# Two graph layers on one core: the node update in six chunks of unequal width, and five pieces of work in other places

## What was changed

The node update has bounds of its own, CS, with chunks of 160, 150, 190, 240, 256 and 254 nodes; the layer norm of the setup keeps its five. FIRST becomes 0, 8, 18, 30, 45, 62, and the pieces of chunk 1 may be placed from step -2 on. Mean, variance and table of a chunk stand at steps last-4, last-3 and last-2 instead of last-5, last-4 and last-3. Besides: the load of w1h is issued after the second chunk of x instead of after the first; the index copy for the last gather follows the first relu of the last full turn; the arithmetic on the ranks stands ahead of the last take_up; the feature, target and key rows of groups 0 and 1 are loaded ahead of the table windows of both. The remaining edits replace size(c) and chunk(c) by the new widths and slices.

```diff
 NCH = -(-N // NC)
 NTS = -(-N // P)
 BLK = KC + 1
+CS = [0, 160, 310, 500, 740, 996, N]
+NCC = len(CS) - 1
...
 GATES = (CI - 1) * GP
 TR = NT // 3
-FIRST = [0] + [int((NC * c - W - 12) * NE / (N * GE)) + 1 for c in range(1, NCH)] + [NG]
-assert GATES >= 2 * KC * 3 * HD and NG == CI * CU + 1 and NG % 2 == 1 and NT == 3 * TR
+FIRST = [0] + [int((CS[c] - W - 12) * NE / (N * GE)) + 1 for c in range(1, NCC)] + [NG]
...
+        def part(l, c):
+            return slice(CS[c], CS[c + 1]) if l else chunk(c)
+
+        def width(l, c):
+            return CS[c + 1] - CS[c] if l else size(c)
+
+        def tile_rows(t):
+            c, half = t // 2, (width(1, t // 2) + 1) // 2
+            return (CS[c], half) if t % 2 == 0 else (CS[c] + half, width(1, c) - half)
+
         def rows(t):
...
         def phase(g):
-            return sum(g >= f for f in FIRST[1:NCH])
+            return sum(g >= f for f in FIRST[1:NCC])
 
         PLAN = {}
-        for c in range(1, NCH):
-            first, steps = FIRST[c - 1], FIRST[c] - FIRST[c - 1]
+        for c in range(1, NCC):
+            first, last = FIRST[c - 1] if c > 1 else -2, FIRST[c]
+            room = max(last - first - 5, 1)
             work = [("nodes", 0), ("nodes", 1)] + [(kind, j) for j in range(KC) for kind in ("r", "z", "n")]
             for k, item in enumerate(work):
-                PLAN.setdefault(first + k * (steps - 5) // len(work), []).append((c,) + item)
+                PLAN.setdefault(first + k * room // len(work), []).append((c,) + item)
             for k, kind in enumerate(("mean", "var", "table")):
-                PLAN.setdefault(first + steps - 5 + k, []).append((c, kind, 0))
+                PLAN.setdefault(last - 4 + k, []).append((c, kind, 0))
...
             for c in range(NCH):
                 sp.dma_start(xT[:, :, chunk(c)], a["xT"][:, :, chunk(c)]).then_inc(x_ld[c], 16)
-                if c == 0:
+                if c == 1:
                     load(w1h[:, :, :], "w1h", w1h_loaded)
                     sp.dma_start(b1_all[:, :], a["b1"].broadcast_to([P, HD])).then_inc(w1h_loaded, 16)
...
-            def step(g, q):
+            def rows_in(g, q):
                 need(sp, e_hid, g - 1)
...
                 need(sp, e_eq, g - 1)
                 sp.dma_start(key_row[:, q, :], keys_of(g)).then_inc(e_k[q], 16)
+
+            def window_in(g, q):
                 base = sp.value_load(near_i[0:1, ds(g, 1)], min_val=0, max_val=N - 1)
...
-            for c in range(NCH):
+            def step(g, q):
+                rows_in(g, q)
+                window_in(g, q)
+
+            for c in range(NCC):
                 first, last = FIRST[c], FIRST[c + 1]
-                step(first, first % 2)
+                if c == 0:
+                    rows_in(0, 0)
+                    rows_in(1, 1)
+                    window_in(0, 0)
+                    window_in(1, 1)
+                    first += 1
+                else:
+                    step(first, first % 2)
                 first += 1
                 if first % 2:
                     step(first, 1)
...
                     relu(i, r, range(CU))
                     if r < quads:
                         index(i + 1, r)
+                    elif r == 0:
+                        s.activation(idx[:, 0, :], src0[:, (NG - 1) * GT:NG * GT], ACT.Copy).then_inc(c_idx, 1)
                     if r == 0 and not (isinstance(i, int) and i == 0):
                         strips_out(i - 1, GT * i)
...
             with act.Fori(1, CI - 1) as i:
                 turn(i)
             turn(CI - 1, 0)
-            s.activation(idx[:, 0, :], src0[:, (NG - 1) * GT:NG * GT], ACT.Copy).then_inc(c_idx, 1)
             relu(CI, 0, range(CU))
...
             def table_out(t):
                 act.wait_ge(tb[1]["mm"], t + 1)
                 need(act, tb[1][f"st{t % 2}"], 16 * (t // 2))
-                s.activation(table[1][t % 2][0:rows(t), :], banks[table_bank[1][t % 2]][0:rows(t), 0:P], ACT.Copy, scale=float(P) ** -0.5).then_inc(tb[1]["out"], 1)
+                n0, n = tile_rows(t)
+                s.activation(table[1][t % 2][0:n, :], banks[table_bank[1][t % 2]][0:n, 0:P], ACT.Copy, scale=float(P) ** -0.5).then_inc(tb[1]["out"], 1)
                 act.wait_ge(tb[1]["out"], t + 1)
-                act.dma_start(G_d[t * P:t * P + rows(t), :], table[1][t % 2][0:rows(t), :]).then_inc(tb[1][f"st{t % 2}"], 16)
+                act.dma_start(G_d[n0:n0 + n, :], table[1][t % 2][0:n, :]).then_inc(tb[1][f"st{t % 2}"], 16)
...
@@ -693,16 +721,16 @@
                     need(dve, ln[l]["norm"], c - 1)
                 else:
                     need(dve, ln[l]["norm"], c)
-                v.tensor_tensor(dev[l][c % 2][:, :, 0:size(c)], xT[:, :, chunk(c)], banks[mean_bank[l][c % 2]][:, 0:size(c)].unsqueeze(1).broadcast_to([P, KC, size(c)]),
+                v.tensor_tensor(dev[l][c % 2][:, :, 0:width(l, c)], xT[:, :, part(l, c)], banks[mean_bank[l][c % 2]][:, 0:width(l, c)].unsqueeze(1).broadcast_to([P, KC, width(l, c)]),
...
-                for c in range(NCH):
+                for c in range(NCC):
                     own = slice(FIRST[c], FIRST[c + 1])
-                    v.tensor_scalar(near_f[:, own], base_f[:, own], float(NC * (c + 1) - W if c + 1 < NCH else N), None, ALU.min)
+                    v.tensor_scalar(near_f[:, own], base_f[:, own], float(CS[c + 1] - W if c + 1 < NCC else N), None, ALU.min)
...
             dve.wait_ge(c_oh, GT * CI + 1)
             dve.wait_ge(c_deg, CI)
             v.tensor_copy(oh_sum[:, :, :], oh[:, 0, :, :]).then_inc(c_sum, 1)
-            take_up(CI)
             dve.wait_ge(t_rank, NG)
             link(v.tensor_scalar(rank[:, :], rank[:, :], 0.5, None, ALU.is_lt))
             link(v.tensor_scalar(src_f[:, :], src_f[:, :], trash[:, :], None, ALU.subtract))
@@ -876,6 +903,7 @@
             v.tensor_scalar(src_f[:, :], src_f[:, :], trash[:, :], None, ALU.add)
             link(v.tensor_scalar(rank[:, :], rank[:, :], trash[:, :], None, ALU.add))
             dve.sem_inc(placed, 1)
+            take_up(CI)
             dve.wait_ge(c_acc, CI + 1)
...
             def reset_part(c, j):
-                n, r, cnd = KC * c + j, gate[0][:, 0:size(c)], cand[0][:, 0:size(c)]
+                n, r, cnd = KC * c + j, gate[0][:, 0:width(1, c)], cand[0][:, 0:width(1, c)]
                 dve.wait_ge(d_sig, n + 1)
                 dve.wait_ge(d_n, n + 1)
-                v.scalar_tensor_tensor(cnd, banks[6][:, NC:NC + size(c)], b_hh[:, 2 * KC + j:2 * KC + j + 1], r, ALU.add, ALU.mult).then_inc(d_step, 1)
+                v.scalar_tensor_tensor(cnd, banks[6][:, NC:NC + width(1, c)], b_hh[:, 2 * KC + j:2 * KC + j + 1], r, ALU.add, ALU.mult).then_inc(d_step, 1)
                 dve.wait_ge(d_step, 5 * n + 1)
-                v.tensor_tensor(cnd, cnd, banks[6][:, 0:size(c)], ALU.add).then_inc(d_t, 1)
+                v.tensor_tensor(cnd, cnd, banks[6][:, 0:width(1, c)], ALU.add).then_inc(d_t, 1)
...
             def table_tile(l, t):
-                bank, nodes = banks[table_bank[l][t % 2]], slice(t * P, t * P + rows(t))
+                bank = banks[table_bank[l][t % 2]]
+                n0, n = tile_rows(t) if l else (t * P, rows(t))
+                nodes = slice(n0, n0 + n)
                 pe.wait_ge(ln[l]["norm"], t // 2 + 1)
                 if l == 0:
                     need(pe, tb[l]["out"], t - 1)
@@ -1108,9 +1138,9 @@
                     pe.wait_ge(ln[l]["dev"], t // 2 + 1)
                 for k in range(KC):
                     if l == 0:
-                        last = mm(bank[0:rows(t), :], hT[:, k, nodes], w1h[:, k, :], start=(k == 0), stop=(k == KC - 1))
+                        last = mm(bank[0:n, :], hT[:, k, nodes], w1h[:, k, :], start=(k == 0), stop=(k == KC - 1))
                     else:
-                        last = mm(bank[0:rows(t), k * F:(k + 1) * F], hT[:, k, nodes], w_in[:, min(k, 1), :], start=True, stop=True)
+                        last = mm(bank[0:n, k * F:(k + 1) * F], hT[:, k, nodes], w_in[:, min(k, 1), :], start=True, stop=True)
                 last.then_inc(tb[l]["mm"], 1)
...
             def candidate_sums(c, j):
                 need(pe, d_t, KC * c + j)
-                gate_sum(banks[6][:, NC:NC + size(c)], whh, 2, j, hT[:, :, chunk(c)], True, True)
-                gate_sum(banks[6][:, 0:size(c)], wih, 2, j, aggT[:, 0:KC, chunk(c)], True, True).then_inc(d_n, 1)
-
```

More of the change, by code:

```diff
@@ L32 @@
 TR = NT // 3
-FIRST = [0] + [int((NC * c - W - 12) * NE / (N * GE)) + 1 for c in range(1, NCH)] + [NG]
-assert GATES >= 2 * KC * 3 * HD and NG == CI * CU + 1 and NG % 2 == 1 and NT == 3 * TR
+FIRST = [0] + [int((CS[c] - W - 12) * NE / (N * GE)) + 1 for c in range(1, NCC)] + [NG]
+assert GATES >= 2 * KC * 3 * HD and max(b - a for a, b in zip(CS, CS[1:])) <= NC and NG == CI * CU + 1 and NG % 2 == 1 and NT == 3 * TR
 def need(engine, semaphore, value):
@@ L482, in square @@
                 need(act, ln[l]["var"], c - 1 + l)
```

(56 more changed lines are left out.)

## The program it belongs to

```python
h = relu(layernorm(x))
# layer 0
m = relu(concat([h[src], edge_attr_128]) @ W1.T + b1) @ W2.T + b2
agg = segment_sum(m, dst)
gi, gh = agg @ W_ih.T + b_ih, h @ W_hh.T + b_hh
r, z = sigmoid(gi_r + gh_r), sigmoid(gi_z + gh_z)
n = tanh(gi_n + r * gh_n)
x = x + h + batchnorm((1 - z) * n + z * h)
# layer 1
h = relu(layernorm(x))
s, v = (h[:, :128] @ w_s)[dst], (h[:, 128:] by w_v)[dst]
W = (ssp(f @ W1 + b1) @ W2 + b2) * edge_weight
agg = segment_sum(products of s, v, y and W, src)
out = x + outputs(agg)
```

## The kernel as it stood

| what | before |
|---|---|
| device time, median of three | 1292.23 us |
| profiled execution: its time / its span | 1289.66 / 1287.7 us |
| TensorE matmul busy | 1097.2 us (85%) |
| VectorE busy | 880.1 us (68%) |
| GpSimd busy | 831.3 us (65%) |
| ScalarE busy | 547.7 us (43%) |
| scatter to the accumulators (L452), from two of three buffers: count, mean | 216, 1573 ns |

### Profiler output for the unedited kernel

One profiled execution on the slowest core, in us unless ns is written; L12 is line 12 of the kernel. 1 busy time (PEld: TensorE's weight loads), 2 busy tenths in 40 slices (PEclk: granted clock), 3 DMA queues, 4 the chain that ended last, 5 costly groups with the idle time before them and its releaser, 6 DMA issues. The chain is left out here.

```text
span 1287.7 us, 23338 instructions
## 1 busy us (share of the span) xinstructions
PE 1097.2 (85%) x6032; PEld 673.2 (52%) x6032; DVE 880.1 (68%) x2408; ACT 547.7 (43%) x1136; POOL 831.3 (65%) x656
## 2 busy tenths in 40 slices
PE   6979999999999995976997999799979997877616
PEld 4523333333334332764885687567756874444315
DVE  6757788888878883134677677766776887666415
ACT  2124555555545552012564256525552574333203
POOL 2057777777777761001677788887778888888830
PEclk9989999999999996986998799879987997556559
DMA  7469899889898882002676677777667777777673
GB/s 246 187 213 307 297 301 307 291 310 300 292 314 291 302 290 77 1 1 43 92 98 91 100 111 103 106 106 103 99 98 107 113 108 107 112 113 108 82 174 107
DMA packets 193927, 212.69 MB, mean 165 GB/s; under 512 B 40068, under 2 KB 166534, under 8 KB 193084
## 3 DMA queue, kind: packets, MB, share of 16 engines
q0 software_dynamic: 72576, 127.44, 46.9%
q1 hardware_dynamic: 118860, 82.14, 22.5%
q10 hardware_dynamic: 2416, 2.18, 0.6%
HBM read 157.47 MB, written 54.18 MB: 164 GB/s over the span
## 5 line engine op out<-in xcount | busy, mean ns | idle before, releaser
L452 POOL DMA_INDIRECT acc_d<-slots,idx x216 | 339.7, 1573 | 193.6 <-ACT slots L599 120.1
L417 POOL DMA_INDIRECT slots<-P_d,idx x324 | 312.6, 965 | 175.2 <-issue 103.1
L513 ACT ACTIVATE slots<-slots 128x512 f32<-128x512 f32 x324 | 198.9, 630 | 211.6 <-DVE slots L827 211.4
L1289 PE MATMUL bank<-slots 128*128 128x256 f32 x648 | 228.1, 485 | 63.1 <-DVE slots L984 47.7
L827 DVE TENSOR_TENSOR slots<-slots,quad 128x512 f32<-128x512 f32 x324 | 207.4, 680 | 65.2 <-DMA slots<-P_d,idx 63.8
L1289 PEld LDWEIGHTS bank<-slots 128*128 128x128 f32 x648 | 139.5, 233 | 114.0 <-DVE slots L984 64.5
L452 POOL DMA_INDIRECT acc_d<-edges,idx x108 | 171.6, 1589 | 37.7 <-issue 24.7
L1148 PE MATMUL quad<-w1e,ea 128*128 128x512 f32 x328 | 153.6, 611 | 12.7 <-DVE slots L827 6.6
L1148 PE MATMUL quad<-w1e,w 128*128 128x512 f32 x320 | 148.4, 606 | 2.7 <-DVE slots L827 2.7
L1225 PE MATMUL bank<-hT,big 128*128 128x256 f32 (+1 forms) x480 | 112.5, 377 | 1.8 <-DVE aggT L914 1.8
L1225 PE MATMUL bank<-aggT,big 128*128 128x256 f32 (+1 forms) x480 | 110.9, 373 | 0.0
(11 more groups left out here) (184 smaller groups left out, 1482.7 us busy)
## 6 DMA issues: line engine op xcount, KB each, us to landing
key_row<-keys_d SPq DMA_DIRECT2D x162, 128.0 KB
ea<-eaT_in SPq DMA_DIRECT2D x41, 256.0 KB
w<-eaT_in SPq DMA_DIRECT2D x40, 256.0 KB
big<-gates_in SPq DMA_DIRECT2D x19, 328.0 KB, 6.7
acc_d<-aggT SPq DMA_DIRECT2D x4, 1408.0 KB, 9.3
slots<-P_d,idx POOLq DMA_INDIRECT x324, 6.1
w1h<-dst_d SPq DMA_DIRECT2D x324, 8.0 KB
w1h<-G_d SPq DMA_DIRECT2D x324, 16.0 KB
```

The costliest lines, as they stand in the source:

```text
L417: gp.indirect_dma_start(slots[:, CU * r + u, :], None, P_d[:, :], bass.IndirectOffsetOnAxis(ap=idx[:, r, u:u + 1], axis=0)).then_inc(gathe ...
L452: gp.indirect_dma_start(acc_d[j], bass.IndirectOffsetOnAxis(ap=idx[:, q, j:j + 1], axis=0), sums[q][:, j, :], None, compute_op=ALU.add).th ...
L513: s.activation(slots[:, CU * r + u, :], slots[:, CU * r + u, :], ACT.Relu).then_inc(c_relu, 1)
L1289: last = mm(banks[4][:, (j % 2) * MSG:(j % 2 + 1) * MSG], eq[q][:, j, :], msg[q][:, j, :], start=True, stop=True)
```

## A guess before measuring

The prediction took a serial chain ahead of the pipeline and GpSimd's 7.5 us a group inside it as the bounds. 37 us saved ahead less 18 us lost inside gave 19 us faster, 1273 us, between 1258 and 1285.

## On the chip

The kernel now needs 1.5% more time.

The changed kernel takes 1310.86 us (median of four, 1310.22 to 1319.67) beside 1293.02 us for the one before on the same chip: a ratio of 1.015 over all runs, with a 95% interval of 1.0111 to 1.0188 (the two medians alone give 1.014). It is 18 us slower, and the forecast of 1273 us, between 1258 and 1285, did not hold. The profiled execution took 1319.67 us and is the longest of the four, 9 us over the median.

A forecast was written before the change was run, and what follows sets the result against it.

The forecast's parts named there:

- the chain ahead of the pipeline: Ahead of the pipeline all work is serial, so shortening it shortens the kernel; chunk 0's update at 160 nodes saves 24 us.
- the small moves: Ahead of the pipeline: last gather's index copy 5 us, rank arithmetic 2, later w1h load 4, early rows for groups 0 and 1 2.
- the sum of 37 us ahead of the pipeline: Total saving forecast before the pipeline: 24 us from chunk 0's narrower update plus terms of 5, 2, 4 and 2 us.
- the mechanism of the loss: In the pipeline, GpSimd's floor is 7.5 us a group, while steps packed with node matmuls take TensorE about 10 us.
- the extra loss at 18 us: In the pipeline, packed steps exceed GpSimd's floor; buffers that GpSimd drains absorb part, leaving 18 us lost.
- slower outcome: Packed steps of chunks 1 to 4 and the later table hardly absorbed: 45 us of loss, 1300 us, chance 0.04.
- The late table: At chunk boundaries, the later table, if hardly absorbed, costs a few us each, within the 45 us loss of the slower outcome.

## Afterwards

### Why the prediction was wrong

The main cause: the new widths crowd the node update into too few steps of a pipeline that GpSimd already fills. With the old widths put back and all else kept, the kernel took 1276.8 us (ratio 0.9882 to before) instead of 1310.9 (1.015). With the old widths and their pieces squeezed into 7 steps a chunk, instead of 11 or 12, it took 1324.8 us: 48 us for packing alone.

Three words are needed. A step is what TensorE does for one of the 81 groups, with the pieces of node update (two batches of matmuls each) that stand behind it; a packed step has two or three pieces, a light step none or one. The floor is the 7.43 us from one group's first scatter to the next when GpSimd does not wait. The excess is what the 80 distances hold above it.

- Right: the chain ahead of the pipeline. The prediction took 24 us off the update of chunk 0, and the trace shows 70.1 us become 46.4. The wait of 5.4 us for the last gather is gone, the setup's first table matmul stands 4.9 us earlier, and the wait between the last sums and the node update is 2 us shorter. With the old widths and the old steps of the table, which leaves the small moves and the earlier start of chunk 1, the kernel took 1273.85 us, 1.2% or some 16 us less than before; the prediction had 13 us for the small moves.
- Partly wrong: the sum of 37 us ahead of the pipeline. The first scatter came 27.7 us earlier in the profiled execution, the longest of its kernel, and 31 to 36 us earlier in the three variants that keep the new widths (with the table one step earlier, with the rows of two groups ahead of the windows, with the pieces over one step more). The node update there starts 7.7 us earlier, since the edge loop took some of the setup's gain back; in the six variants with the same loop it starts 11 to 14 us earlier. And chunk 1's pieces at the very first steps stretch the start: from the first table matmul behind chunk 0 to the first scatter it is 22.5 us instead of 18.9.
- Right: the mechanism of the loss. GpSimd's floor is 7.43 us a group (7.5 in the prediction), and packed steps exceed it: 9.4 us with two pieces of 240 nodes, 9.85 with two of 256. The prediction had about 10, from 52 us of TensorE for 256 nodes; 24 batches of 1.73 us and one of 8.95 make 50.5. It was too short for the steps of three pieces of 190 nodes, which took 10.7 us and, where a piece waited for a sigmoid, 12.6.
- Wrong, and this is the step that failed: "part is absorbed by the buffers that GpSimd drains, and I put the extra loss at 18 us". The extra loss was 57 us in the profiled executions (excess of 89.8 us over the floor, against 32.6 before), and some 46 us by the medians. The packed steps were not absorbed, as three steps of chunk 2 show, by TensorE's first sums of a group and GpSimd's first scatter of it:

```profile
662.05 1.03 PE L1319 MATMUL bank<-slots 128*128 128x256 f32 x4
...
664.48 1.55 POOL L478 DMA_INDIRECT acc_d<-slots,idx  x1 [6.03 <-issue]
...
672.72 1.03 PE L1319 MATMUL bank<-slots 128*128 128x256 f32 x4
...
675.14 1.55 POOL L478 DMA_INDIRECT acc_d<-slots,idx  x1 [3.53 <-issue]
...
685.31 1.03 PE L1319 MATMUL bank<-slots 128*128 128x256 f32 x4
...
687.74 1.55 POOL L478 DMA_INDIRECT acc_d<-edges,idx  x1 [5.34 <-ACT edges L627]
```

  TensorE's steps are 10.67 and 12.59 us long, and the scatters follow each other by 10.66 and 12.60. How far ScalarE's copy of a group's sums runs ahead of its scatter shows what is in the buffers: in the changed kernel it is 1.4 us, about the least seen, for groups 9 to 13 and 19 to 25, where the pieces are packed. The light steps ahead of each bring it to 6.0 us at group 7 and 5.8 at group 17, but the chunk boundary eats that before the packed steps begin: TensorE waits 6.44 us for feature rows at 642.11 us and 4.28 at 738.96, and the lead falls to 2.2 us at group 8 and 1.8 at group 18. A light step can build a lead but cannot make up lost time, because GpSimd at its floor sets it.
- Also missing in the sum: a term for the chunk boundaries, which the prediction named only in its slower outcome. The groups at the five boundaries (8, 9, 18, 19, 30, 31, 45, 46, 61 and 62) hold 31.6 us of the excess, against 5.1 at the four boundaries before. These groups hold the wait for the new table and the first packed step of the next chunk together. The other packed steps of chunks 1 to 3 (groups 1 to 3, 10 to 13 and 20 to 25) hold another 39.9 us.
- The prediction named the other side: packed steps that are hardly absorbed, and a few us at each boundary, 1300 us. That is what happened, at 1311, and a chance of 0.04 was far too small for it: the number of packed steps was known and their length nearly so, while the absorption was a guess.
- The late table (mean, variance and table of a chunk one step later), which the prediction put into the same sentence, is a small part by the clock. Put one step earlier it saves some 0.5% at the new widths, within overlapping intervals, and nothing that can be measured at the old ones: it took the boundary groups from 31.6 to 8.5 us and put 17.6 us on the four groups behind the new place of the mean. Moving the table, the rows or the pieces within the ten groups of chunk 2 left the excess of groups 8 to 18 at 22 to 25 us in the changed kernel and in three variants; with the old widths, a chunk of 256 nodes in 17 groups cost 8 us (groups 15 to 31).

The Trainium skill, "Perfetto Trace Analysis", Optimization Strategy, says of kernels whose most-contended engine changes over time that "performance may be improved by interleaving those regimes". The traces here agree within a bound: node work among the groups cost little at up to two pieces a step where light steps stood between (with the old widths put back, 26.6 us of excess for 994 nodes), and in packed steps it cost its full length above the floor.

What stays open: how the 63 us of excess that the new widths add (89.8 against 26.6) divide into packed steps, waits of the layer norm, waits at the boundaries and the work of the sixth chunk, which no run added without crowding; the runs moved cost from one to another and did not take one away alone. A narrow first chunk with more even widths behind it was not tried.

### What to carry to other kernels

Work that is moved from a serial stage into a pipeline is free only as far as each step stays under the floor of the engine that fills it; count the step lengths one by one, not the mean. A burst above the floor is lost for good, since the light steps behind it are held at the floor, unless a measured lead is there to absorb it. When a size sets a deadline, as the first chunk's width does for all the chunks behind it, price the deadline along with the saving.

### What the runs showed of the hardware

The store of the last table took far longer than the others. A piece of 127 rows, issued at 1103.27 us in the changed kernel, landed 9.37 us later by the chain of work that ended last, and the load of the next window started at 1112.87. With the old widths put back, a piece of 113 rows let the window's load go after 7.4 us:

```profile
1073.39 0.67 ACTq L598 DMA_DIRECT2D G_d<-b_all  x1
...
1080.80 1.72 SPq L378 DMA_DIRECT2D w1h<-G_d  x4
```

Pieces of 75, 95, 120 and 128 rows let it go within 2.9, 2.4, 2.3 and 2.1 us of issue (633.76 to 636.70, 732.05 to 734.40, 839.69 to 842.02 and 969.06 to 971.11 in the changed kernel). In the kernel before, the last 226 nodes are stored as 128 and 98 rows instead of twice 113, and the load went 2.9 us after the issue of the second (1085.28 to 1088.22). The Trainium skill, "DMA: Bandwidth & Descriptors", section "Why a DMA increments its semaphore by 16 and not by 1", says that the number of DMA engines at work is the largest one up to 16 that divides the row count, with 127 partitions on a single one. The durations agree: 113, like 127, has no such divisor but 1, while 98 has 14 and 95 has 5. No run here changed the row count alone.

TensorE's granted clock was lower in steps without node pieces: 0.63 in the empty steps that follow the packed ones when the old widths are squeezed into 7 steps a chunk (23.14 us busy of 30 for 154 matmuls), against 0.98 in steps of one or two pieces with the old widths in 11 or 12 steps (26.27 us for 211). Emptying a step thus took few of TensorE's busy microseconds away.
